# Another order for the first two groups of a transformer block: all experts of group 0 first, group 1's tiles behind them

**Trace summary.** One profiled execution on the slowest core, in us unless ns is written; L12 is line 12 of the kernel. 1 busy time (PEld: TensorE's weight loads), 2 busy tenths in 40 slices (PEclk: granted clock), 3 DMA queues, 4 the chain that ended last, 5 costly groups with the idle time before them and its releaser, 6 DMA issues.

```text
span 634.1 us, 11713 instructions; the slowest of 8 cores (631.0 to 634.1 us)
## 1 busy us (share of the span) xinstructions
PE 610.7 (96%) x3818; PEld 297.9 (47%) x3818; DVE 325.0 (51%) x637; ACT 178.4 (28%) x313; POOL 96.7 (15%) x170
## 2 busy tenths in 40 slices
PE   7879989999999999999999999999999999999995
PEld 3634444444445555555444444444555555444442
DVE  4573654453345664566745262634765465632332
ACT  2131221011135544554101100114455555201100
POOL 4140212311102212000122112201211000011001
PEclk9999999999999999999999999999999999999998
DMA  9999955899528999900197919904996200064014
GB/s 186 198 183 250 204 183 167 165 150 274 174 35 168 207 208 163 154 2 2 36 254 193 161 42 213 275 26 106 210 241 144 35 1 1 2 200 134 0 36 164
DMA packets 48553, 87.93 MB, mean 139 GB/s; under 512 B 23904, under 2 KB 24048, under 8 KB 47472
## 3 DMA queue, kind: packets, MB, share of 16 engines
q0 software_dynamic: 24560, 69.29, 49.3%
q1 hardware_dynamic: 23936, 17.90, 13.8%
HBM read 87.70 MB, written 16.84 MB: 165 GB/s over the span
## 4 chain that ended last, share of the span: by engine, by line
PE 77%; DMA 9%; DVE 6%; issue 3%; ACT 2%; POOL 1%; DVEq 0%; SPq 0%; POOLq 0%; ACTq 0%
PE PS L851 33%; PE PS L875 21%; PE PS L896 7%; PE PS L883 4%; PE PS L908 4%; DMA XF<-x 2%; DMA Wsh<-wsh 2%; PE PS L943 2%; PE PS L927 2%; DMA Vs<-gates 2%; DVE nmx L1120 2%; DMA Wv<-x 2%; PE PS L930 2%; ACT Pb L1217 1%; PE PS L963 1%
## 5 line engine op out<-in xcount | busy, mean ns | idle before, releaser
L851 PE MATMUL PS<-XN,Wgu 128*128 128x512 bf16 x896 | 198.9, 379 | 2.2 <-DMA Wgu<-wgu 2.2
L851 PEld LDWEIGHTS PS<-XN,Wgu 128*128 128x128 bf16 x896 | 86.5, 98 | 103.0 <-issue 2.8
L875 PE MATMUL PS<-W,HT 128*128 128x512 bf16 x448 | 105.8, 379 | 2.8 <-DVE HT L1085 2.8
L1176 ACT ACTIVATE sil<-PS 128x512 bf16<-128x512 f32 x62 | 36.9, 597 | 209.6 <-PE PS L851 194.9
L1217 ACT ACTIVATE Pb<-PS,nmx 128x128 bf16<-128x128 f32 (+3 forms) x128 | 58.7, 525 | 84.5 <-DVE nmx L1120 84.5
L1101 DVE TENSOR_TENSOR res<-PS,res 128x512 f32<-128x512 f32 x64 | 43.8, 691 | 73.7 <-PE PS L875 35.7
L875 PEld LDWEIGHTS PS<-W,HT 128*128 128x128 bf16 x448 | 42.9, 98 | 51.3 <-issue 3.4
L896 PE MATMUL PS<-XN,Wqk 128*128 128x512 bf16 x256 | 59.8, 379 | 0.0
L697 POOL TENSOR_TENSOR rs<-ve,mhalf 128x1 f32<-128x1 f32 x32 | 20.5, 639 | 214.1 <-DVE ve L995 214.1
L1120 DVE TENSOR_REDUCE nmx<-PS 128x2 f32<-128x256 f32 (+1 forms) x64 | 50.9, 817 | 3.5 <-PE PS L930 3.1
L765 POOL DMA_DIRECT2D out<-res x31 | 17.0, 549 | 213.9 <-DVE res L1101 213.9
(11 more groups left out here) (102 smaller groups left out, 555.6 us busy)
## 6 DMA issues: line engine op xcount, KB each, us to landing
res<-x POOLq DMA_DIRECT2D x32, 512.0 KB, 8.4
out<-res POOLq DMA_DIRECT2D x31, 512.0 KB, 5.2
XF<-x POOLq DMA_DIRECT2D x24, 512.0 KB, 11.2
Wqk<-wqk POOLq DMA_DIRECT2D x16, 512.0 KB, 8.0
G<-gates SPq DMA_DIRECT2D x7, 1024.0 KB, 10.8
Wgu<-wgu POOLq DMA_DIRECT2D x8, 512.0 KB, 15.6
Wv<-wv POOLq DMA_DIRECT2D x4, 1024.0 KB, 14.8
W<-w POOLq DMA_DIRECT2D x1, 2560.0 KB, 32.0
```

The source lines that it names most:

```text
L851: ins = t_.matmul(PS[:, b, t0:512], w[:, ci, c0:c0 + P], xn[:, ci, t0:512], start=(ci == 0), stop=(ci == CI - 1))
L875: ins = t_.matmul(PS[:, b, :], h_of(g, u)[:, P * t:P * (t + 1)], W3[:, k, cols], start=(k == 0), stop=(k == 9 and not attended))
L1176: s.activation(out=sil[:, i % NSIL, :], in_=PS[:, BANK[step], :], func=AF.Silu).then_inc(a_sil, 1)
```

**Starting point.**

| | before |
|---|---|
| median of 3 runs | 635.51 us (635.46 to 638.15) |
| profiled execution | 635.68 us |
| its span, slowest core | 634.1 us |
| TensorE matmul busy | 610.7 us (96%) |
| VectorE busy | 325.0 us (51%) |
| ScalarE busy | 178.4 us (28%) |
| GpSimd busy | 96.7 us (15%) |
| granted TensorE clock, cores | 0.994 to 0.998 |

**Reference program.**

```python
xn = _layernorm(x, axis=-1)
x = x + _L0_attn_ref(xn, ...) + _L0_ffn_ref(xn, ...)
# _L0_ffn_ref, E = 8 experts of I = 128, shared part IS = 256, C = 1024, K = 6:
out_shared = silu(xf @ ws1) * (xf @ ws2) @ ws3
probs = softmax(xf @ wr)
topk_w, topk_i = top_k(probs, K)              # then scaled to sum 1, spread out as w_full
h = silu(einsum('nc,eci->nei', xf, w1)) * einsum('nc,eci->nei', xf, w2)
out_routed = einsum('nei,eic,ne->nc', h, w3, w_full)
```

**Modification.** Group 0 does all its eight experts before any unit of group 1. SyncE holds back tiles 4, 5 and 6 until experts 4, 5 and 6 have landed (before: the two parts of the shared weights and expert 0); tile 7 goes with tile 6. GpSimd issues experts 2 to 7 in one go, then W3 behind tile 7's statistics, then tiles 8 and 9 and the residuals. Group 1's shared units are done in halves, as group 0's were: the first 256 tokens once two tiles are turned. The downs of group 0 stand among group 1's units 3 to 7. Tiles 8 to 11 lose their `xt` steps, and so are turned by DMA.

```diff
@@ def first_groups():
     yield ("xt", 3)
-    yield ("w", "e23")
+    yield ("w", "e27")
     yield ("ugh", 0, "s1")
     yield ("uuh", 0, "s1")
     yield from unit(0, "s0")
     yield ("router", 0)
-    yield ("ln_stat", 4)
     yield from unit(0, "s1")
-    yield ("ln_norm", 4)
-    yield ("ln_stat", 5)
     yield ("rank", 0)
-    yield ("ln_norm", 5)
     yield from unit(0, 0)
+    yield ("gate", 0)
+    for e in range(1, 5):
+        yield from unit(0, e)
+    yield from ln(4)
+    yield from unit(0, 5)
+    yield from ln(5)
+    yield from unit(0, 6)
     yield ("xt", 4)
-    yield ("gate", 0)
-    yield ("w", "e47")
-    yield from unit(0, 1)
     yield ("xt", 5)
+    yield from ln(6)
+    yield ("ln_stat", 7)
+    yield from unit(0, 7)
+    yield ("ln_norm", 7)
+    yield ("w", "w3")
+    yield ("ugh", 1, "s0")
+    yield ("uuh", 1, "s0")
+    yield ("xt", 6)
+    yield ("xt", 7)
     yield ("gb", 0)
-    yield ("ln_stat", 6)
-    yield ("ln_norm", 6)
-    yield from unit(0, 2)
-    yield ("ln_stat", 7)
-    yield ("xt", 6)
-    yield ("ln_norm", 7)
+    yield ("ugh", 1, "s1")
+    yield ("uuh", 1, "s1")
+    yield from unit(1, "s0")
+    yield from unit(1, "s1")
+    yield ("router", 1)
     yield ("w", "x8")
-    yield from unit(0, 3)
-    yield ("xt", 7)
+    yield from unit(1, 0)
+    yield ("rank", 1)
+    yield from unit(1, 1)
+    yield ("gate", 1)
+    yield ("w", "res")
     yield ("hg", 0, 0)
-    yield from unit(0, 4)
-    yield ("router", 1)
     yield ("hg", 0, 1)
-    yield from unit(1, "s0")
-    yield ("rank", 1)
-    yield from unit(1, "s1")
-    yield ("gate", 1)
-    yield ("w", "w3")
-    yield from unit(1, 0)
+    yield from unit(1, 2)
     yield ("gb", 1)
-    yield from unit(0, 5)
     yield ("hg", 0, 2)
...
+    yield ("hg", 0, 3)
+    yield from ln(8)
+    yield from unit(1, 3)
+    yield from down(0)
     yield from ln(9)
...
     yield from unit(1, 4)
     yield from down(1)
-    yield ("xt", 11)
+    yield from ln(10)
     yield from unit(1, 5)
+    yield ("hg", 1, 0)
+    yield from down(2)
+    yield from ln(11)
+    yield from unit(1, 6)
+    yield ("hg", 1, 1)
+    yield from down(3)
+    yield from ln(12)
+    yield from unit(1, 7)
     yield ("hg", 1, 2)
...
@@ SyncE
                 for n in range(8):
-                    if n == 4:
-                        sy.wait_ge(d_sh[0], 16)
-                    elif n == 5:
-                        sy.wait_ge(d_sh[1], 16)
-                    elif n == 6:
-                        sy.wait_ge(d_wgu[0], 16)
+                    if n in (4, 5, 6):
+                        sy.wait_ge(d_wgu[n], 16)
                     sy.dma_start(out=xf(n), in_=x_of(n)).then_inc(d_x0[n], 16)
@@ GpSimd
-                        elif what == "e23":
-                            load_wgu(2)
-                            load_wgu(3)
-                        elif what == "e47":
-                            for e in range(4, 8):
+                        elif what == "e27":
+                            for e in range(2, 8):
                                 load_wgu(e)
@@ TensorE, the half units
-                        t_.wait_ge(a_tr, 2)
+                        t_.wait_ge(a_tr, tr_copied(4 * g + 1))
```

More of the change, by code:

```diff
@@ L252, in first_groups @@
     yield ("gb", 1)
-    yield from unit(0, 5)
     yield ("hg", 0, 2)
[L255 to L260, removed]
-    yield from ln(9)
[L262 to L272, removed]
+    yield ("hg", 0, 3)
@@ L273, in first_groups @@
+    yield from ln(8)
+    yield from unit(1, 3)
+    yield from down(0)
+    yield from ln(9)
     yield from unit(1, 4)
     yield from down(1)
-    yield ("xt", 11)
+    yield from ln(10)
     yield from unit(1, 5)
-    yield ("hg", 1, 2)
[L278 to L282, removed]
+    yield ("hg", 1, 0)
[4 more added lines that the diff above has]
+    yield from down(3)
```

**Predicted.** TensorE, busy for 96% of the span, bounds the kernel: 6.75 us of waits plus about 2 us of turns, less 2 us for tiles 4 to 7 and 1 to 2 us for down weights, leaves about 5 us: 630.5 us, between 626 and 637.5.

**After the run.** Change in run time: +3.0%.

| | before | changed |
|---|---|---|
| median | 635.49 us | 656.62 us |
| ratio to before | | 1.030, 95% interval 1.027 to 1.034 |
| profiled execution | 635.68 us | 655.78 us |
| its span, slowest core | 634.1 us | 654.2 us |
| spans of the eight cores | 631.0 to 634.1 us | 635.8 to 654.2 us |

A forecast was written before the change was run, and what follows sets the result against it.

The forecast's parts named there:

- Turns by DMA counted as a gain only: Tiles 8 to 11: their four turns leave TensorE, at 0.61 us each less overlap, a gain of about 2 us.
- TensorE's idle time in the first 85 us: Groups 0 and 1: 6.75 us of TensorE waits go; 2 us of new waits come for tiles 4 to 7.
- the forecast gain: Whole kernel: about 5 us faster, for 630.5 us.
- Supply of the experts: Group 0: an expert's 512 KB load in 3.0 to 3.2 us, so experts alone keep step with 3.61 us units.
- The down weights: First down: weights issued near 55 us, needed near 78, earlier landing in 32.0 us; 1 to 2 us of waits.
- The way to the other side: First down: weights again take 32.0 us, TensorE stands some 9 us, VectorE held too, 640 us; slower by over 0.5%: 0.18.
- The rest of the kernel passes an early loss on: After the first two groups: TensorE's stream follows, so idle time that goes early is given back at the end nearly whole.

**Why the prediction was wrong.**

The main cause of the measured loss is the wait of TensorE ahead of group 2 for the transposing DMAs of tiles 8 to 11: 4.7 to 22.5 us, 22.5 on the slowest core, whose span grew by 23.1. It needs both parts of the change. With the new order but TensorE's turns the ratio to the kernel before was 1.000 (0.997 to 1.003), with DMA turns in the old order 1.000 (0.996 to 1.003), with both 1.030 (1.027 to 1.034; this one on another chip, against the kernel before on that chip).

**Turns by DMA counted as a gain only: the step that failed.** The prediction took "about 2 us" for the four turns that leave TensorE and gave the DMA that replaces them no time. The trace before held 20 such turns, of tiles 12 and on (slowest core; the last line gives issue to landing):

```profile
L619 SPq DMA_TRANSPOSE XN<-xn_tm x20: 1217/1334/3472, 111.2 to 484.5; - x20
...
DMA to landing us min/median/max: 5.4/10.4/20.1
```

So a turn of 20 us was there to be read. The trace also showed when tiles 8 to 11 were normalized, 70 to 91 us on the core that became slowest; in the new list VectorE comes to them behind a gating, a unit or two downs, at 87 to 116 us. Four turns through two buffers, begun at 88 us, had to be over by 115. On the slowest core each took 17 to 21 us from issue to landing and tile 11's landed at 136.7. The loads of tiles 10 and 11, which start only when tiles 8 and 9 are normalized, were late with them: tile 11's took 17.6 us, and VectorE waited 4.5 us for it. The 2 us did not show even where the turns cost nothing: in the old order with DMA turns group 2 began at 116.9 us in the mean over the cores, against 116.3 before, in part because the first down now waited 0.5 to 2.9 us on every core, before on two of the eight.

**How the wait divides.** In one run with the stores and residual loads of this stretch held back, the turns of tiles 10 and 11 fell to 4.8 to 7.1 us and the wait to 4.7 to 6.4 us on all cores. About 5 us thus come from the late normalization with a short turn behind it; the rest, up to 17 us, from long turns. With tiles 8 to 11 normalized earlier the wait was 0.9 to 6.2 us on the four cores where the turns of tiles 10 and 11 still took 15 to 21 us, and none on the other four. Either remedy removes most of it.

A long landing is not the time of one turn alone. On the slowest core tile 11's turn was issued at 116.5 us, tile 10's landed at 127.1 and tile 11's at 136.7. While tile 11's was under way, the queue of the turns moved the packets of more than two turns; with the stores held back it moved those of one, 1,056, while tile 11's was under way there (core 0, 114.9 to 119.95 us). First the changed kernel (core 3, 116.5 to 136.7 us; packets, MB, share of 16 engines), then the other:

```profile
q1 hardware_dynamic: 2356, 0.59, 61.4%
```

```profile
q1 hardware_dynamic: 1056, 0.26, 27.6%
```

So a turn that is issued before the one ahead has landed shares its time with it.

**TensorE's idle time in the first 85 us: removed as said, and replaced.** The prediction removed 6.75 us of waits, read on the core that was slowest before, and put 2 us of new ones beside them for tiles 4 to 7. The old waits went; on the core that became slowest they had been 5.35 us, with none at the first down. But tile 4, held back until expert 4 had landed, landed itself only at 46.5 us on the slowest core, and VectorE then passes one tile in 4.2 us (the normalizations of tiles 4 and 5 began at 49.4 and 53.6 us), while TensorE wanted both at 49.8 us: waits of 0.75, 3.57 and 0.35 us, 4.7 in sum. The unit behind took 5.30 us in place of 3.62, 1.7 us more, at a granted clock of 0.67 between 56 and 60 us. This term was 6.4 us, not 2. It is the main reason why the new order by itself, with TensorE's turns, gave 1.000 and not the forecast gain: there TensorE's waits between 26 us and group 2 were 5.3 us in the mean over the cores, against 5.4 before.

**Supply of the experts: right.** Experts alone were to keep step with units of 3.61 us. TensorE waited for no expert on the slowest core, and 0.4 us at most on any core.

**The down weights: less than forecast.** They were to be issued near 55 us, needed near 78, and awaited for 1 to 2 us. They were issued at 61.2 us, took 20.7 us, and the first down began at 83.3 us; the wait was 0.3 us at most on any core.

**The way to the other side: named, but another.** The prediction had the down weights take 32.0 us and hold TensorE 9 us, for 640 us. They held it for 0.3 us at most. Tile 8's load behind them did make VectorE wait, but for 1.1 us on the slowest core and 2.4 us at most; it was the place of the normalizations in the list, and for tiles 10 and 11 the buffers and loads behind it, that made them late.

**The rest of the kernel passes an early loss on.** The premise that idle time in the first groups moves the end nearly whole held, against the forecast: 23.8 us at the start of group 2 became 23.1 us of span. On seven cores the two agree within 2 us; core 6 lost 5 us more behind it.

What is open: why the same turns were long on cores 2, 3, 5 and 6 (tile 11: 17.6 to 20.2 us) and short on cores 0, 1, 4 and 7 (7.1 to 8.8 us), with the same list and issue times within 6.5 us. A part is the turn ahead: on the long cores tile 10's was under way for 3.6 to 10.6 us more when tile 11's was issued, on the short ones for 2.1 us at most. But counted from that landing tile 11's still took 9.6 to 14.0 us on the long cores, and 6.4 to 8.3 on the short. The core's own two queues were about as busy on core 7 (60.9% and 53.4% from 104.3 to 119.1 us) as on core 3 (58.9% and 61.4% from 116.5 to 136.7), and moved 248 GB/s against 175. Whether the traffic of other cores made the difference was not tested. It does not belong to the place of a core: in another of the four runs cores 2 and 6 were the longest and core 3 ended at 637.0 us. The hold-back also does not tell stores from loads.

**What to carry to other kernels.**

A turn moved from TensorE to a DMA trades half a microsecond of a busy engine for a latency that depends on the traffic beside it and on the turn ahead of it, here 4 to 23 us. Before moving it, write down when the tile is ready and when it is needed, and price the chain through its buffers, the loads that wait for them included, at the slowest landing that the trace shows. Two changes that are each neutral can be costly together: here one took the slack that the other needed.

**What the runs showed of the hardware.**

A transposing DMA of one 128 x 1,024 bf16 tile, 256 KB, took between 4.1 and 22.8 us from issue to landing over all runs of this case (4.1 to 21.8 us in the kernel before alone). Its packets are small. The four more turns of the changed kernel are seen in the queue's lines, before (core 5) and after (core 3; kind: packets, MB, share of 16 engines):

```profile
q1 hardware_dynamic: 23936, 17.90, 13.8%
```

```profile
q0 software_dynamic: 24560, 69.29, 49.0%
q1 hardware_dynamic: 28160, 18.95, 18.3%
```

That is 4,224 packets and 1.05 MB for four turns: 1,056 packets of some 250 bytes each, 66 on each engine if the 16 share them evenly. A packet of the other queue lasted 0.209 us in the mean (49.0% of 654.2 us, times 16, over 24,560).

The Trainium skill says in DMA: Bandwidth & Descriptors, section Queues, rings and completion order, that each engine goes round the queues that have work, one packet at a time. As an estimate by that rule, 66 packets that each wait for one of the other queue lose 66 x 0.209 = 13.8 us, where the other queue always has one. A turn's own packets took 1.4 us of all engines with the stores held back (27.6% of 5.05 us), so that a turn would take about 15 us. On core 3 the other queue was busy for 59 to 70% of the time from 94 to 137 us, and tiles 9, 10 and 11 landed 10.7, 11.6 and 9.6 us after the tile ahead of each; with the stores and loads held back tile 11's turn took 4.8 to 6.6 us from issue to landing. These lie below the rule's 15 us, as they must where the other queue is not always busy; the order of the packets itself was not looked at. The 17 to 21 us from issue to landing in the changed kernel are no test of it, as they hold part of the turn ahead.

The Trainium skill, in DMA: Bandwidth & Descriptors, section Latency and other measured facts, also gives 261 GB/s for a transposing DMA (with a non-contiguous middle dimension), at which 256 KB would take 1.0 us by an estimate. The 1.4 us of engine time above are not far from it; the landing, which the kernel waits for, took 4.1 us at the least, and the measured landings decide.

TensorE's granted clock fell with its waits: it was 0.50, the 1.2 GHz level, from 120 to 130 us of the changed kernel, where TensorE had no work, and the first unit after the wait took 5.35 us in place of 3.62. After the 3.57 us wait at tile 5 the next unit took 5.30 us, at 0.67 between 56 and 60 us. These waits cost more than their own length.
